# Weight casts moved to GpSimd, and the down-projection load moved behind a chunk's first tile

## The diff under test

All casts of weights are done by GpSimd (`tensor_copy` in its queue). Before, VectorE cast Wq, Wg and Wo, ScalarE cast Wv, and the two took turns in the feed-forward block. The load of a chunk's w_down stood before the chunk's first token tile; it now stands, in the program, behind that tile's matmuls.

```diff
-    def load_square_weight(w_dram, slot_sb, slot_res, cast_eng="vector"):
+    def load_square_weight(w_dram, slot_sb, slot_res, cast_eng="gpsimd"):
...
-            if cast_eng == "scalar":
-                P.op("scalar", lambda e, kc=kc, sl=sl: e.copy(slot_sb[:, kc, :], stg[sl][:]),
-                     reads=[r_stg[sl]], writes=[slot_res[kc], r_stg[sl]])
-            else:
-                P.op(cast_eng, lambda e, kc=kc, sl=sl: e.tensor_copy(slot_sb[:, kc, :],
-                                                                     stg[sl][:]),
-                     reads=[r_stg[sl]], writes=[slot_res[kc], r_stg[sl]])
+            P.op("gpsimd", lambda g, kc=kc, sl=sl: g.tensor_copy(slot_sb[:, kc, :],
+                                                                 stg[sl][:]),
+                 reads=[r_stg[sl]], writes=[slot_res[kc], r_stg[sl]])
...
-        if wrr[0] % 2 == 0:
-            P.op("vector", lambda v, dst_ap=dst_ap, k=k, width=width: v.tensor_copy(
-                dst_ap, wstg[k][:, 0:width]),
-                reads=[rwstg[k]], writes=[dst_res, rwstg[k]])
-        else:
-            P.op("scalar", lambda s, dst_ap=dst_ap, k=k, width=width: s.copy(
-                dst_ap, wstg[k][:, 0:width]),
-                reads=[rwstg[k]], writes=[dst_res, rwstg[k]])
+        P.op("gpsimd", lambda g, dst_ap=dst_ap, k=k, width=width: g.tensor_copy(
+            dst_ap, wstg[k][:, 0:width]),
+            reads=[rwstg[k]], writes=[dst_res, rwstg[k]])
...
-            load_fdc(ic)
             for t in range(NT):
...
                     if t == NT - 1 and ic + 1 < NIC:
                         load_q(ic + 1, q)
+                if t == 0:
+                    load_fdc(ic)
                 P.op("scalar", lambda s, fx=fx: s.activation(fpool[fx][:, 0:ICW],
```

## The computation

```python
    x = x + _layernorm(_L0_attn_ref(_layernorm(x, axis=-1), L0_attn_Wq, L0_attn_Wv, L0_attn_Wg, L0_attn_Wo, L0_attn_beta, L0_attn_ln_g, L0_attn_ln_b), axis=-1)
    x = x + _layernorm(_L0_ffn_ref(_layernorm(x, axis=-1), L0_ffn_w_gate, L0_ffn_w_up, L0_ffn_w_down), axis=-1)
...
        # attention: scan of states with lam * prev + v, y = q * states
        y = (y - mu) * jax.lax.rsqrt(var + LN_EPS) * ln_g + ln_b
        gate = jax.nn.silu(x @ Wg)
        y = y * gate
        return y @ Wo
...
        h = jax.nn.silu(jnp.einsum('bsh,hi->bsi', x, w_gate)) * jnp.einsum('bsh,hi->bsi', x, w_up)
        h_sparse = _sparsify_2to4(h)
        return jnp.einsum('bsi,ih->bsh', h_sparse, w_down)
```

## Baseline

| what | value |
|---|---|
| three runs | 7170.26, 7702.05, 7816.91 us |
| the profiled execution's own time | 7177.31 us |
| its span (slowest core) | 7175.8 us |
| TensorE busy | 4382.6 us (61%) |
| VectorE busy | 2069.8 us (29%) |
| ScalarE busy | 961.1 us (13%) |
| GpSimd busy | 165.6 us (2%) |
| mean granted TensorE clock | 0.83 |
| transpose of a drain (L675) waited for SiLU (L738) | 704.6 us, the longest wait 82.9 us |
| first matmuls of a tile (L727) waited for its activations (`bp<-s_xn3T`) | 690.1 us, the longest wait 33.0 us |

### One profiled run, no edit

One profiled execution on the slowest core, in us unless ns is written; L12 is line 12 of the kernel. 1 busy time (PEld: TensorE's weight loads), 2 busy tenths in 40 slices (PEclk: granted clock), 3 DMA queues, 4 the chain that ended last, 5 costly groups with the idle time before them and its releaser, 6 DMA issues.

```text
span 7175.8 us, 50947 instructions; the slowest of 8 cores (7144.3 to 7175.8 us)
## 1 busy us (share of the span) xinstructions
PE 4382.6 (61%) x19374; PEld 2029.4 (28%) x19374; DVE 2069.8 (29%) x2748; ACT 961.1 (13%) x953; POOL 165.6 (2%) x232
## 2 busy tenths in 40 slices
PE   1348885574375884884784784684784685434443
PEld 0114442342132331331332332332332332211111
DVE  2523333222344322322232232232232322222222
ACT  3201111111001111101111111101111101100000
POOL 0000000000000000000000000000000000000000
PEclk9998887787687997997997897897897897766666
DMA  6200002223533114225225334324324334422223
GB/s 211 82 12 36 36 36 67 100 78 119 179 120 143 54 59 165 58 59 148 75 54 140 80 61 132 88 55 133 88 59 123 97 59 111 112 79 73 74 67 98
DMA packets 122392, 649.25 MB, mean 90 GB/s; under 512 B 13604, under 2 KB 13604, under 8 KB 72996
## 3 DMA queue, kind: packets, MB, share of 16 engines
q1 hardware_dynamic: 92198, 461.43, 19.5%
q0 software_dynamic: 29952, 184.56, 11.9%
HBM read 453.00 MB, written 192.94 MB: 90 GB/s over the span
## 4 chain that ended last, share of the span: by engine, by line
PE 57%; DMA 20%; DVE 11%; ACT 6%; issue 4%; DVEq 0%; SPq 0%; ACTq 0%; POOL 0%; POOLq 0%
PE psB L689 15%; PE psA L727 12%; PE psA L730 12%; PE psB L363 8%; DMA stg<-w_up 8%; PE psA L363 5%; PE psA L343 2%; DMA stg<-w_down 2%; DMA bp<-s_xn3T 2%; DMA s_acc<-wslotB 2%; ACT fp L738 2%; ACT bp L749 2%; DVE stats L317 1%; DMA fp<-s_acc 1%; DMA fp<-x 1%
## 5 line engine op out<-in xcount | busy, mean ns | idle before, releaser
L727 PE MATMUL psA<-wslotA,bp 128*128 128x512 bf16 x4096 | 1587.1, 387 | 733.1 <-DMA bp<-s_xn3T 690.1
L730 PE MATMUL psA<-wslotA,bp 128*128 128x512 bf16 x4096 | 1585.1, 387 | 0.0
L727 PEld LDWEIGHTS psA<-wslotA,bp 128*128 128x128 bf16 x4096 | 408.0, 100 | 1251.5 <-issue 789.7
L730 PEld LDWEIGHTS psA<-wslotA,bp 128*128 128x128 bf16 x4096 | 407.3, 99 | 499.3 <-issue 35.9
L363 PE MATMUL psB<-wslotA,bp 128*128 128x512 bf16 x2048 | 484.5, 401 | 44.5 <-ACT bp L348 44.5
L363 PE MATMUL psA<-wslotB,bp 128*128 128x512 bf16 x1536 | 353.6, 393 | 203.2 <-DMA bp<-s_ygT 203.2
L689 PE MATMUL psB<-wslotB,t_mat 128*128 128x512 bf16 x1472 | 401.9, 441 | 108.9 <-DVE bp L762 88.3
L689 PE MATMUL psB<-wslotB,l_mat 128*128 128x512 bf16 x1440 | 388.0, 437 | 123.5 <-DVE bp L762 90.9
L697 DVE COPY wslotB<-psB 128x2048 f32<-128x2048 f32 x128 | 293.3, 2292 | 572.4 <-PE psB L689 572.4
L738 ACT ACTIVATE fp<-psA 128x1024 f32<-128x1024 f32 x128 | 131.0, 1024 | 2260.0 <-PE psA L730 2259.8
L689 PE MATMUL psB<-wslotB,fp 128*128 128x512 bf16 x1184 | 314.3, 432 | 89.3 <-DVE bp L762 75.9
(11 more groups left out here) (131 smaller groups left out, 3312.0 us busy)
## 6 DMA issues: line engine op xcount, KB each, us to landing
s_acc<-wslotB POOLq DMA_DIRECT2D x128, 1024.0 KB, 7.9
stg<-w_gate SPq DMA_DIRECT2D x128, 512.0 KB, 4.3
stg<-w_up SPq DMA_DIRECT2D x128, 512.0 KB, 4.7
stg<-w_down SPq DMA_DIRECT2D x64, 1024.0 KB, 6.7
bp<-s_xn3T SPq DMA_DIRECT2D x128, 512.0 KB, 3.3
fp<-x SPq DMA_DIRECT2D x48, 1024.0 KB, 5.2
stg<-Wq SPq DMA_DIRECT2D x16, 1024.0 KB, 6.2
stg<-Wv SPq DMA_DIRECT2D x16, 1024.0 KB, 5.8
```

Source lines behind the costliest of these rows:

```text
L727: ins = tt.matmul(psA[:, n * 512:(n + 1) * 512], xT[:, kc, :], fgc[:, kc, n * 512:(n + 1) * 512], start=(kc == 0), stop=(kc == KC - 1))
L730: ins = tt.matmul(psA[:, 1024 + n * 512:1024 + (n + 1) * 512], xT[:, kc, :], fuc[:, kc, n * 512:(n + 1) * 512], start=(kc == 0), stop=(kc ...
```

## Expected

TensorE bounds the feed-forward chunks, weight loads the seven changes between them. Seven savings of 18 us, about 125 us, less 79 us for square weights and first load, give 46 us; forecast 7120 us from 7177, range 6960 to 7270.

## Timing with the edit

New time over old: 0.9716, so faster.

In executions that compare, the changed kernel takes 0.9716 of the time before, 95% interval 0.9593 to 0.9839: 2.8% faster, between 1.6% and 4.1%, so that whether it is more than 2% stays open. The profiled execution took 6967.71 us against 7177.31 us, 209.6 us less.

A forecast was written before the change was run, and what follows sets the result against it.

The forecast's parts named there:

- the drains hide under the load: Each of seven feed-forward chunk changes: with casts on GpSimd, three drains run under the w_gate/w_up load, saving 34 us.
- the first tile runs under w_down: Each chunk change: moving the w_down load behind the first tile starts that tile some 19 us sooner.
- the second tile waits: Each chunk change: the second tile's activation load queues behind eight w_down loads, giving back about 20 us.
- the price of GpSimd's cast: Weight casts: 1.6 us for 1024 elements, 3.2 us for 2048; each chunk's w_gate/w_up load 99 us instead of 84.
- the price for the square weights: Four square weights: 1 us lost a tile, 64 us for 64 tiles, all exposed.
- the first w_gate and w_up load: First feed-forward weight load: loses 15 us more through GpSimd's slower casts.
- The rule behind it: Load chain of staging transfer plus cast over two buffers: 5.2 us a pair becomes 6.2; square weights lose 1 us a tile.
- the order's gain for seven changes only: Moving the w_down load: some 19 us sooner for the first tile, counted at seven chunk changes.
- The summed 46 us: Whole kernel: about 125 us saved in seven chunk changes, minus 79 us lost on square weights and first load.
- a cast of 1 us: Whole kernel: if GpSimd casts nearer 1 us per 1024 elements, the gain is over 200 us.
- The rival that would have made it slower: Casts of 2.4 and 4.8 us: chunk loads 27 us longer, square tiles 1.8; about 7330 us. Slower by over 2%: 0.15.

## Review

### Why the prediction was right in kind and wrong in size

**The forecast.** 7120 us from 7177 us, 0.8% faster, with 58% on no change over 2%. The kernel became 2.8% faster (interval 1.6% to 4.1%, so it may or may not be over 2%), 209.6 us in the profiled execution. The chance of faster by over 2% had been put at 0.27.

**The main cause.** The seven changes of chunk in the feed-forward stage got 29.5 us shorter each, 206.8 of 209.6 us. Two parts of like size make it up, shown by running each alone. With the casts on GpSimd alone the kernel took 7085 us where the kernel before took 7166.45, 81 us less: SiLU no longer stood behind 16 casts in ScalarE's queue, nor its product behind 16 in VectorE's, TensorE's wait for SiLU fell from 704.6 to 163.9 us, and the three drains (a token tile's transposes and its matmuls with w_down) ran under the load of w_gate and w_up. With the w_down load moved alone it took 7046 us, 121 us less: the first tile's matmuls ran while w_down was on its way, and the wait for SiLU stayed, at 694.3 us.

**Right: the drains hide under the load, and the first tile runs under w_down.** The prediction gave 34 and 19 us a change to these. After, the first change had 35 us of TensorE work in the load stretch (11.4 before), and 16 us in the w_down stretch (0.4 before). These terms hold for the two parts together and cannot be read one by one: 34 us for the casts less some 5 for a longer load, and 19 less 20 for the order, would give nearly all to the casts and nothing to the order, where the runs gave 81 and 121 us.

**Right: the second tile waits.** The prediction gave back 20 us a change, as its activation transfer queues behind eight w_down transfers. In the first change TensorE waited 68.8 us for activations in two waits, of which the longer, for the first tile, was 47.0, so 21.8 us for the second tile. With the order changed alone that wait was 13.5 us, and not for activations: the w_down load began under the drains as before, but SiLU and product of the first tile stood behind its casts on ScalarE and VectorE.

**Wrong, and the step that failed: the price of GpSimd's cast.** The prediction drew 1.6 us for 1024 elements and 3.2 us for 2048 as a straight line through a 1-element fill and a 128-element select, both of other operations and far smaller. The casts took 1.04 and 1.89 us; GpSimd is as fast as ScalarE was (1.04 and 1.90 us), and slower only than VectorE (0.69 and 1.23 us). So the load of w_gate and w_up grew by about 5 us (84.2 to 88.7 us in the first change) and not by 15: 34 + 19 - 5 - 20 = 28 us a change, which is the measured 29.5 us within 2 us. From 1024 to 2048 elements the cast grew by 853 ns, 0.83 ns an element. The Trainium skill, in "GPSIMD Engine Reference", section 3.1, "Elementwise — side-by-side cycle accounting", says of element-wise loops: "For k ≤ 2 the body is RD/WR-port-bound at 1.03 cyc/elem", and reckons with 1.2 GHz. Taken for a cast, that is an estimate of 0.86 ns an element, and the trace is within 4% of it.

**Wrong: the price for the square weights.** The prediction had 64 us for Wq, Wv, Wg and Wo, and 15 us more for the first w_gate and w_up load. Putting the square weights' casts back alone made the changed kernel 9 to 21 us faster (6949.0 and 6950.7 us). The size of the cast explains most of it: Wv was cast by ScalarE in 1.90 us, so it lost nothing, and the other three lost 0.66 us a tile where 2 us had been put. The rule behind it, that half of a longer cast comes out at every tile, was too dear as well: with every cast made twice the time rose by 131 us, where that rule had led to about 260 us. The feed-forward weights' transfers, up to 3400 us, took 4.0 us at the median from issue to landing instead of 4.8 us. What made them shorter stays open: longer casts leave more time between transfers, which would fit, but in that trace half of the cores also ran some 200 us behind the others.

**Left out: the first chunk.** The prediction took the order's gain for seven changes only. The first chunk, too, runs its first tile's matmuls under the w_down load. With the order changed alone, the SiLU of its tile 1 starts 12 us earlier (medians over the cores); with the casts on GpSimd alone it starts 11 us later; with both it starts within about 1 us of where it did, where the prediction had given up 79 us.

**Sums that do not close.** The line through the two small operations gives 1.58 ns an element, so 1.7 and 3.3 us, not 1.6 and 3.2. The summed 46 us leave 7131 us, not 7120. For a cast of 1 us the prediction named over 200 us, and the measured 209.6 us look like it, but that is in part luck: its own terms with the casts as measured give about 165 us (27.4 us in each of seven changes, less 21 for the square weights and 6 for the first load). The changes gave 29.5 us each, and the start of the first chunk lost nothing.

**The rival that would have made it slower**, casts of 2.4 and 4.8 us, fell with the measured cast (its own terms add up to some 7280 us, not the 7330 stated). Even with two casts for each tile, 2.1 and 3.8 us, the kernel took 7098.5 us, still under the 7166.45 us before.

**Not the cause: TensorE's clock.** The mean granted clock rose from 0.830 to 0.841, but the stretches between the changes of chunk took 3298 us after and 3300 us before. The clock is lower where TensorE idles (0.59 in the 84 us of load before, 0.74 in the 89 us after), which fits a mean that rose as idle time went.

**What of the gain was given back.** Hiding 34 us of drains alone made the first change only 17 us shorter. The w_down load could no longer begin under the drains: with the activation transfer it took 39 us instead of 25, and the w_gate/w_up load 87.5 us instead of 84; 34 - 14 - 3.5 is 16.5 us. With both parts in place, three accumulator stores are issued together at that point, behind the 32 casts in GpSimd's queue, and the DMA engines are 89% busy; how much of the w_down time is theirs was not tried apart.

### What to carry to other kernels

A cast that waits for a transfer belongs in a queue that has nothing urgent behind it. What matters is less how fast the engine is than who stands behind it: of TensorE's 704.6 us of waiting for a SiLU, 541 came from casts of 1 us and less that themselves waited for transfers. And waiting time that goes is not time gained: with the casts moved alone those 541 us were worth 81. When a stage boundary has several serial pieces (load, drain, second load, first tile), list for each what may run under what; hiding one gives only as much as the next piece does not take back. Here the two parts, 81 and 121 us, added up.
Do not extrapolate an instruction's time from one 128-element row to 2048 elements: give the slope a range, and put its low end into the sum as well.

### What the runs showed of the hardware

GpSimd's cast from float32 to bf16 of 128 partitions takes 1.04 us for 1024 elements and 1.89 us for 2048, the same as ScalarE's and 1.5 times VectorE's. The medians are the minima; the longest took 2.0 us (2.9 us for 2048).

The long ones came together with VectorE. Some of VectorE's operations on two operands in SBUF became longer where a GpSimd cast ran; here is one of them, before and after (ns min/median/max, first to last start in us):

```profile
L762 DVE TENSOR_TENSOR bp<-bp x128: 424/425/426, 2357.8 to 7105.6; 128x256 bf16<-128x256 bf16 x128
L754 DVE TENSOR_TENSOR bp<-bp x128: 424/426/2125, 2342.9 to 6895.6; 128x256 bf16<-128x256 bf16 x128
```

The one of 2.12 us started at 2342.91 us, 0.04 us behind a GpSimd cast of 1.89 us, and ended 0.27 us behind it. The other way round, a cast that takes 1.89 us alone took 2.87 us from 2350.32 us on, beside a VectorE multiplication of 1.22 us that had started at 2350.22. VectorE's multiplications that read one operand from PSUM did not change (1.22 us before and after). VectorE lost 158 us of busy time where its own casts had taken 187; these longer operations are 28 of the missing 29 us. That this cost the kernel any time is not shown.

With casts made twice, the two buffers' pair of tiles took 0.7 us longer where each cast had grown by 1.05 us, and the staging transfers were shorter; whether the longer casts are the cause is open.
